# A transformer layer with routed experts on eight cores: loads in halves, turned products on other engines, routing weights in finer transfers, last down products tile by tile

### What is the reference?

```
x = layernorm(x + attention(x))     # 16 heads of 8 channels, rotary turn, causal softmax, projection
x = layernorm(x + ffn(x))

# attention: qkv = x @ Wqkv + bqkv; q = rope(q); k = rope(k)
#   rope: even' = even*cos - odd*sin;  odd' = even*sin + odd*cos
# ffn:
scores = softmax(x @ gate_w.T)                 # 16 experts in 4 groups
keep the 2 groups with the largest maximum, then the 4 best experts; c = their scores, else 0
a = silu(x @ w1[e]) * (x @ w3[e])              # e = 0..15, inner size 64
y = sum over e of c[e] * (a[e] @ w2[e])        # routed experts
z = (silu(x @ ws1) * (x @ ws3)) @ ws2          # shared expert, inner size 128
ffn = y + z
```

### What was edited?

- Opening: the small table is issued first, by SyncE; the first sequence's tokens and the near table are loaded in two halves of 64 partitions, one by each issuing queue, and `chooser` comes before `sin`. ScalarE's queue now has the two halves ahead of `wqk`.
- The first near k copy goes to VectorE, beside ScalarE's copy of q.
- Second sequence: the two turned products (`qs`, `ks`) are taken from PSUM by ScalarE with their bias (`take_opened`) and multiplied by the sine on GpSimd (`turn_second`); VectorE keeps the two others, now at two steps. Five zero products (`keep_warm`) stand at step -5, behind the wait for the first of these copies; all zero products read `nil`.
- The routing weights of both sequences come in parts of 1, 1, 2 and 4 chunks.
- The last three `down` products run tile by tile, statistics of each tile follow at once, the inverse deviations are made in two halves, and the stores of both sequences are four instead of three.

```diff
-ITEM_AFTER = {3: ("tc", 1), 5: ("td", 1), 11: ("y1", 0)}
+ITEM_AFTER = {3: [("tc", 1)], 5: [("td", 1)], 11: [("y1", 1), ("y1", 2), ("y1", 3)]}
...
-           18: [13, 14, 15, 16, 17]}
+           18: [13, 14]}
+TAIL = (15, 16, 17)
...
-WARM = 14
-CHOSEN_PARTS = [[(0, 4), (4, 8)], [(0, 1), (1, 3), (3, 8)]]
+WARM, WARM_AT = 14, {-5: 5}
+CHOSEN_PARTS = [[(0, 1), (1, 2), (2, 4), (4, 8)], [(0, 1), (1, 2), (2, 4), (4, 8)]]
...
-OPENING_AT = {-9: (0, "v"), -8: (1, "ks"), -7: (1, "q"), -6: (1, "qs"), -5: (1, "k"), -1: (1, "v")}
-ROPE_AT = -5
+OPENING_AT = {-9: (0, "v"), -8: (1, "ks"), -7: (1, "qs"), -6: (1, "q"), -5: (1, "k"), -3: (1, "v")}
+TAKE_AT = {-7: "ks", -6: "qs"}
+TURN_AT = {-7: "ks", -6: "qs"}
+ROPE_AT = {-6: "q", -5: "k"}
-COPY_V_AT = 0
+COPY_V_AT = -2
...
         @block.sync
-            sp.dma_start(xt[0][:, :], xt_in[:, 0:T]).then_inc(xt_loaded[0], 16)
-            sp.dma_start(near_table[:, :], near_in).then_inc(near_table_loaded, 16)
+            sp.dma_start(table[:, :], small_in).then_inc(small_loaded, 16)
+            sp.dma_start(xt[0][0:HALF, :], xt_in[0:HALF, 0:T]).then_inc(xt_loaded[0], 16)
+            sp.dma_start(near_table[0:HALF, :], near_in[0:HALF, :]).then_inc(near_table_loaded[0], 16)
...
+            def turn_second(name):
+                side = names.index(name) // 2
+                pool.wait_ge(taken, TAKEN_NO[name])
+                pool.wait_ge(roped_ready[side], 1)
+                nc.gpsimd.tensor_tensor(rope_sin[:, side, :], opened[:, side, :], sin[:, :], ALU.mult).then_inc(turned_ready[side], 1)
...
-            root(3, 2)
+            for half in range(2):
+                pool.wait_ge(spread_ready, 4 + half)
+                tiles = slice(2 * half, 2 * half + 2)
+                nc.gpsimd.tensor_tensor(rstd[2][:, tiles], var[:, tiles], minus_half[:, tiles], ALU.pow).then_inc(rstd_ready, 1)
...
         @block.scalar
-            act.dma_start(table[:, :], small_in).then_inc(small_loaded, 16)
+            act.dma_start(xt[0][HALF:P, :], xt_in[HALF:P, 0:T]).then_inc(xt_loaded[0], 16)
+            act.dma_start(near_table[HALF:P, :], near_in[HALF:P, :]).then_inc(near_table_loaded[1], 16)
             act.dma_start(wqk[:, :], wqk_in).then_inc(wqk_loaded, 16)
+            act.dma_start(chooser[:, :, :, :].rearrange("p n a m -> p (n a m)"), chooser_in.bitcast(BF16)).then_inc(chooser_loaded, 16)
             act.dma_start(sin[:, :], sin_in).then_inc(sin_loaded, 16)
-            act.dma_start(chooser[:, :, :, :].rearrange("p n a m -> p (n a m)"), chooser_in.bitcast(BF16)).then_inc(chooser_loaded, 16)
...
+            def take_opened(name):
+                act.wait_ge(opening_product, OPENING_NO[1, name])
+                i = names.index(name)
+                nc.scalar.activation(opened[:, i // 2, :], OPENING_BANK[1][name], ACT.Identity,
+                                     bias=bcol[:, i:i + 1]).then_inc(taken, 1)
...
         @block.tensor
+                if s in WARM_AT:
+                    pe.wait_ge(taken, TAKEN_NO["ks"])
+                    keep_warm(psO, WARM_AT[s])
...
+            for t in range(TT):
+                for m in TAIL:
+                    if t == 0:
+                        wait_hidden_values(pe, m)
+                    last = nc.tensor.matmul(y_tile(1, t), hidden_values(m)[:, P * t:P * t + P], w2c[:, columns(m)],
+                                            start=False, stop=(m == TAIL[-1]))
+                last.then_inc(tile_added, 1)
...
         @block.vector
             rope(0, 1)
+            dve.wait_ge(near_chosen, 2)
+            nc.vector.tensor_scalar(ks[0][:, 0, :], NEAR_BANK[0][1], ones_row, None, ALU.add).then_inc(near_copied_vector, 1)
             rope(0, 3)
...
-            for k in range(1, 4):
-                norm2(1, k)
-            for t in range(TT // 2, TT):
-                last = nc.vector.tensor_scalar(res[1][:, t, :], y_tile(1, t), mv[2][:, t, 0:1], rstd[2][:, t:t + 1],
-                                               ALU.subtract, ALU.mult)
-            last.then_inc(res_ready[1], 1)
+
+            def tail_statistics(half):
+                for t in (2 * half, 2 * half + 1):
+                    dve.wait_ge(tile_added, t + 1)
+                    own(nc.vector.bn_stats(st[:, t, :], y_tile(1, t)))
+                    own.wait()
+                    own(nc.vector.bn_aggr(mv[2][:, t, :], st[:, t, :]))
+                own.wait()
+                tiles = slice(2 * half, 2 * half + 2)
+                nc.vector.tensor_scalar(var[:, tiles], mv[2][:, tiles, 1], EPS, None, ALU.add).then_inc(spread_ready, 1)
+
+            tail_statistics(0)
+            tail_statistics(1)
+            dve.wait_ge(rstd_ready, 4)
+            nc.vector.scalar_tensor_tensor(out=shift[1][:, 0:2], in0=mv[2][:, 0:2, 0], scalar=-1.0, in1=rstd[2][:, 0:2],
+                                           op0=ALU.mult, op1=ALU.mult).then_inc(scales_ready, 1)
+            dve.wait_ge(rstd_ready, 5)
+            for t in (3, 2):
+                nc.vector.tensor_scalar(res[1][:, t, :], y_tile(1, t), mv[2][:, t, 0:1], rstd[2][:, t:t + 1],
+                                        ALU.subtract, ALU.mult).then_inc(res_ready[1], 1)
```

More of the change, by code:

```diff
@@ L80 @@
 ITEM_AT_STEP = item_table()
-ITEM_BETWEEN = {2: ("ta", 3), 3: ("tb", 1), 6: ("te", 1), 8: ("ct", 1)}
-ITEM_AFTER = {3: ("tc", 1), 5: ("td", 1), 11: ("y1", 0)}
+ITEM_BETWEEN = {2: [("ta", 3)], 3: [("tb", 1)], 6: [("te", 1)], 8: [("ct", 1)]}
+ITEM_AFTER = {3: [("tc", 1)], 5: [("td", 1)], 11: [("y1", 1), ("y1", 2), ("y1", 3)]}
 def items_of_chunk(n):
-    return [items[n] for items in (ITEM_BETWEEN, ITEM_AFTER) if n in items]
+    return ITEM_BETWEEN.get(n, []) + ITEM_AFTER.get(n, [])
 HIDDEN_AT_STEP = {37: 0, 39: 1}
@@ L156 @@
 XB_AT = {18: 0, 21: 1}
-OPENING_AT = {-9: (0, "v"), -8: (1, "ks"), -7: (1, "q"), -6: (1, "qs"), -5: (1, "k"), -1: (1, "v")}
-ROPE_AT = -5
+OPENING_AT = {-9: (0, "v"), -8: (1, "ks"), -7: (1, "qs"), -6: (1, "q"), -5: (1, "k"), -3: (1, "v")}
+TAKE_AT = {-7: "ks", -6: "qs"}
+TAKEN_NO = {name: n + 1 for n, name in enumerate(TAKE_AT.values())}
+TURN_AT = {-7: "ks", -6: "qs"}
+ROPE_AT = {-6: "q", -5: "k"}
 SPLIT_AT = {-3: (0, 0), -2: (1, 0), -1: (0, 1), 0: (1, 1), 1: (0, 2), 2: (1, 2)}
 ROUND_AT = {-2: (0, 0), -1: (1, 0), 0: (0, 1), 1: (1, 1)}
-COPY_V_AT = 0
+COPY_V_AT = -2
 SIDE_AT_STEP = {
@@ L227, in layer_kernel @@
         flat = probs[:, :, :, :].rearrange("p a u n -> p (a u) n")
-        noughts = flat[:, 0, 0:T // 2].bitcast(BF16)
         ot = sb("ot", [P, T])
@@ L274, in layer_kernel @@
             rest = early("rest", [P, 2, T])
+            opened = early("opened", [P, 2, T])
             parts = [early(f"parts{b}", [P, 2, SPLIT, T], BF16) for b in range(B)]
@@ L306, in layer_kernel @@
         OPENING_NO = {one: n + 1 for n, one in enumerate(((0, "q"), (0, "k"), (0, "qs"), (0, "ks"), (0, "v"), (1, "ks"),
-                                                          (1, "q"), (1, "qs"), (1, "k"), (1, "v")))}
+                                                          (1, "qs"), (1, "q"), (1, "k"), (1, "v")))}
         NEAR_BANK = [[psA[1][:, 0:T], psA[1][:, T:2 * T]], [psR[1][:, :], psR[0][:, :]]]
@@ L314, in layer_kernel @@
         sin_loaded = sem("sin_loaded")
-        near_table_loaded = sem("near_table_loaded")
+        near_table_loaded = [sem(f"near_table_loaded{half}") for half in range(2)]
         chooser_loaded = sem("chooser_loaded")
@@ L324, in layer_kernel @@
         w2_loaded = sem("w2_loaded")
-        noughts_ready = sem("noughts_ready")
+        nil_ready = sem("nil_ready")
         rows_clear = [sem(f"rows_clear{b}") for b in range(B)]
@@ L336, in layer_kernel @@
         near_copied = sem("near_copied")
+        near_copied_vector = sem("near_copied_vector")
+        taken = sem("taken")
+        turned_ready = [sem(f"turned_ready_{side}") for side in "qk"]
         rope_ready = [sem(f"rope_ready_{side}") for side in "qk"]
@@ L391, in y_tile @@
         def y_tile(b, t):
-            return psO[:, P * t:P * t + P] if b == 0 or t < 2 else ring_bank("y1", 0)[:, P * (t - 2):P * (t - 2) + P]
+            return psO[:, P * t:P * t + P] if b == 0 or t == 0 else ring_bank("y1", t)[:, 0:P]
         def hidden_values(m):
@@ L403, in split_add @@
         def split_add(engine, ops, b, side):
-            engine.wait_ge(rope_ready[side], 2 * (b + 1))
+            engine.wait_ge(rope_ready[side], 2 + b)
             if b:
+                engine.wait_ge(turned_ready[side], 1)
                 engine.wait_ge(part_ready[side][0], b)
@@ L484, in _ @@
             sp.dma_start(bp[:, :], bproj.rearrange("(a n) -> a n", a=1).broadcast_to([P, E])).then_inc(x_loaded, 16)
-            sp.wait_ge(rope_ready[0], 2 * B)
-            sp.wait_ge(rope_ready[1], 2 * B)
+            sp.wait_ge(rope_ready[0], 3)
+            sp.wait_ge(rope_ready[1], 3)
+            sp.wait_ge(turned_ready[0], 1)
+            sp.wait_ge(turned_ready[1], 1)
             sp.wait_ge(v_ready, B)
@@ L507, in _ @@
                         if b == 0:
```

(66 more changed lines are left out.)

### Where does the old version spend its time?

The page is one execution under the profiler, slowest core; times in us unless marked ns, Lnnn a source line. Parts: engine busy times, 40 slices in busy tenths (PEclk is TensorE's granted clock), DMA queues, the critical chain, the costliest instruction groups (busy, mean ns, idle before and its releaser), DMA issues.

```text
span 163.6 us, 3147 instructions; the slowest of 8 cores (157.6 to 163.6 us)
## 1 busy us (share of the span) xinstructions
PE 136.2 (83%) x1165; PEld 82.6 (51%) x1165; DVE 99.0 (61%) x205; ACT 79.1 (48%) x154; POOL 78.1 (48%) x130
## 2 busy tenths in 40 slices
PE   6986992878999999899868987963999979999850
PEld 2232531634535455346222443653979857887840
DVE  6099589858989898968912162430374825734631
ACT  0315702188878697887973368430027533173001
POOL 8603907359635458748894023006268060627011
PEclk9999599699999999999985599996599999999995
DMA  3970360100244613402300000189200006990002
GB/s 55 222 229 0 117 191 4 48 1 23 56 131 138 175 24 128 117 35 30 122 4 0 0 4 8 28 221 212 54 0 4 2 10 168 198 200 16 0 0 64
DMA packets 9616, 12.44 MB, mean 76 GB/s; under 512 B 1680, under 2 KB 6224, under 8 KB 9592
## 3 DMA queue, kind: packets, MB, share of 16 engines
q1 hardware_dynamic: 8176, 10.92, 26.4%
q10 hardware_dynamic: 1424, 1.31, 3.0%
HBM read 8.75 MB, written 0.59 MB: 57 GB/s over the span
## 4 chain that ended last, share of the span: by engine, by line
PE 48%; ACT 15%; DVE 13%; issue 11%; DMA 8%; POOL 3%; POOLq 1%; ACTq 0%; DVEq 0%
PE psO L946 9%; ACT probs L712 8%; PE psR L933 7%; PE psO L996 5%; DMA wqk<-in_wqk 5%; PE psR L774 4%; PE psA L896 4%; DMA qs<-mrows 3%; PE psA L903 3%; PE psA L763 2%; PE psA L765 2%; PE psA L764 2%; PE psR L996 2%; PE psR L854 2%; PE psR L769 1%
## 5 line engine op out<-in xcount | busy, mean ns | idle before, releaser
L712 ACT ACTIVATE probs<-psR 128x512 f32<-128x512 f32 x80 | 42.8, 604 | 20.1 <-PE psR L933 20.1
L555 POOL TENSOR_SCALAR_AFFINE_SELECT probs<-probs 128x512 f32<-128x512 f32 (+1 forms) x40 | 21.9, 548 | 27.6 <-ACT probs L712 26.5
L946 PE MATMUL psO<-probs,v 128*18 128x512 f32 (+3 forms) x256 | 24.8, 467 | 0.0
L733 ACT ACTIVATE silus<-psA 128x512 f32<-128x512 f32 x18 | 10.7, 598 | 27.5 <-PE psA L765 27.5
L933 PE MATMUL psR<-qs,ks 64*128 64x384 bf16 (+3 forms) x128 | 21.3, 319 | 3.0 <-ACT probs L712 2.3
L896 PE MATMUL psA<-ks,qs 64*128 64x128 bf16 (+3 forms) x128 | 20.2, 307 | 3.3 <-DVE mx L1063 1.5
L1063 DVE TENSOR_REDUCE mx<-psA 128x2 f32<-128x1024 f32 x16 | 19.6, 1223 | 3.3 <-PE psA L903 2.9
L996 PE MATMUL psO<-w2c,a 128*128 128x128 f32 x96 | 14.6, 293 | 5.9 <-POOL a L430 5.3
L903 PE MATMUL psA<-bits 64*128 64x64 bf16 (+1 forms) x256 | 18.0, 208 | 0.0
L933 PEld LDWEIGHTS psR<-qs,ks 64*128 64x128 bf16 x128 | 6.2, 95 | 23.4 <-ACT probs L712 10.8
L996 PEld LDWEIGHTS psO<-w2c,a 128*128 128x128 f32 x96 | 13.2, 203 | 7.6 <-POOL a L430 5.8
(11 more groups left out here) (150 smaller groups left out, 252.9 us busy)
## 6 DMA issues: line engine op xcount, KB each, us to landing
probs<-bounce_c SPq DMA_DIRECT2D x2, 640.0 KB, 9.1
qs<-parts SPq DMA_DIRECT2D x12, 96.0 KB, 2.2
a<-in_w SPq DMA_DIRECT2D x2, 576.0 KB, 4.0
qs<-bounce_c SPq DMA_DIRECT2D x2, 512.0 KB, 7.9
ks<-bounce_c SPq DMA_DIRECT2D x2, 512.0 KB, 11.4
ks<-parts SPq DMA_DIRECT2D x9, 96.0 KB, 2.2
w2c<-in_w SPq DMA_DIRECT2D x1, 576.0 KB, 4.1
xt<-in_xt SPq DMA_DIRECT2D x2, 256.0 KB, 7.7
```

The source lines that it names most:

```text
L555: nc.gpsimd.affine_select(out=at, in_=at, compare_op=ALU.is_ge, fill=0.0, base=0, pattern=pattern, channel_multiplier=-1).then_inc(causal_ ...
L712: nc.scalar.activation(probs[:, j % 2, 2 * u + half, :], ring_bank("b", 2 * s + half)[:, :], ACT.Exp, scale=SCALE).then_inc(ring_freed_act, 1)
L733: nc.scalar.activation(silus[n % S_BUFS], psA[n % 2][:, 0:T], ACT.Silu).then_inc(silu_ready, 1)
L946: last = nc.tensor.matmul(psO[32 * hq:32 * hq + TWO, P * kt:T], v[j // GROUPS][:, kt, 4 * (j % GROUPS) + hq, :], probs[:, j % 2, unit, at: ...
```

### What were the times without the change?

| | us |
|---|---|
| time, median of 2 runs | 165.39 (164.44 to 166.34) |
| the profiled execution's own time | 165.29 |
| its span on the slowest core (core 7) | 163.6 |
| TensorE (PE) busy | 136.2 (83%) |
| TensorE weight loads (PEld) busy | 82.6 (51%) |
| VectorE (DVE) busy | 99.0 (61%) |
| ScalarE (ACT) busy | 79.1 (48%) |
| GpSimd (POOL) busy | 78.1 (48%) |

### Faster or slower?

Run time went down by 5.7%.

The changed kernel takes 155.76 us (median of 11 runs, 154.26 to 157.07). Beside runs of the kernel before on the same chips the ratio is 0.9426, with a 95% interval of 0.9378 to 0.9474: 5.7% faster, which is 9.5 us of the 165.4 us. Runs in which the cores of one die showed a lower clock and took longer are left out of every ratio here.

A forecast was written before the change was run, and what follows sets the result against it. The prediction took the kernel around 110 us to be bound by the first sequence's routing weights; 6.5 us there, 1.2 at the end and 1.3 in the opening gave 9 us, 156.4 us, set at 157.2 for a next wait, between 154.0 and 161.5.

The forecast's parts named there:

- The wait for the weights: Around 110 us, first sequence's routing weights: one-chunk pieces remove 4.25 us idle and 2.5 us slow products; about 6.5 us gained.
- the slow products: TensorE's 5 to 6 us of slow running after the idle 4.25 us: about half, 2.5 us, would go away.
- The landing of the first piece: First sequence's routing weights: a 128 KB piece of one chunk lands in 2.9 us, at about 105.5 us.
- The feared other way: Small transfers queue, the stall moves to chunks 3 to 5, and late `wqk` delays the opening: about 164.5 us.
- The last stage: After the last product: one tile's statistics instead of four, one tile's result ahead of a store; about 1.2 us less.
- The opening: Kernel's start: VectorE gives away two products, copies run side by side, near table lands sooner; 1.3 us counted.
- VectorE's relief of two products: In the opening, VectorE gives away two products of 0.74 us each, part of the 1.3 us counted there.
- The 0.8 us taken off for a next wait: Allowance from 156.4 to 157.2 us for later pieces of the weights or GpSimd's 1.3 us per weighted chunk.

### Why was the prediction right, and where a step failed?

The main cause of the 9.5 us is one wait. The first sequence's routing weights were read back from DRAM four chunks at a time; GpSimd could not begin until 111.9 us, and TensorE, whose order is fixed, stood idle for 4.25 us before the first routed down product and ran slowly after it. With the wide first transfer put back alone the changed kernel took 162.1 us instead of 155.8 us, 6.1 us by the ratios (give or take 1.1); with the first sequence's fine transfers as the only change to the old kernel it took 159.95 us, 5.3 us less (interval 3.6 to 7.0). The prediction was 157.2 us, within 154.0 to 161.5 us, and 155.8 us was measured.

**The wait for the weights, forecast at 6.5 us: right.** It measured 6.1 us, as nearly all of the second sequence's chain hangs on it. Of its two terms the slow products were set too high: 2.5 us forecast, about 1.7 us found. With the wide transfer kept and zero products filling the wait, the granted clock from 110 to 115 us was 1.00 instead of 0.50 (the 2.4 GHz level instead of the 1.2 GHz level), the first eight down products took 1.16 instead of 2.07 us, and the stretch from the weights' arrival to the next residual sum shrank from 5.1 to 3.4 us; the kernel's time fell by 1.2 us by the ratios (give or take 1.6), and the middle of the eight cores' spans was shorter in every run (156.2 to 156.9 against 158.1 to 159.4 us). In the old kernel, too, the clock was 0.53 from 113 to 119 us, right after the idle time. The Trainium skill describes this in "TensorE: Matmul & The Clock Gate", section "HAM oscillation — how this bites in real kernels": a wait for a DMA can be long enough for the gate to throttle, and the next work then starts cold; the traces here agree. It costs the more since the work behind the wait is on the chain.

**The landing of the first piece, forecast 2.9 us after its issue: too early.** It took 4.35 us (98.99 to 103.34 us). The forecast took the landing of one transfer for that of the piece, which is two of them: the first landed in 3.0 us, as forecast, the second was issued 0.6 us later and took about 3.8 us. Why the second took longer was not tested. This cost nothing: the weighted chunk was ready at about 104.6 us and TensorE came to it at 105.52 us. The feared other way, a stall that only moves to chunks 3 to 5, didn't come: GpSimd waited for its third piece for 1.79 us, but the product that needed it had no wait.

**The last stage, forecast at 1.2 us: right.** With the old last stage put back alone the kernel took 157.9 us, 1.3 us more by the ratios (give or take 1.2), and the time from the last product to the end was 6.0 us there and 4.7 us in the changed kernel.

**The opening, forecast at 1.3 us: near in size, wrong in cause.** The failed step is that VectorE's relief of two products would bring it. With all four products of the second sequence's rotary turn back on VectorE, and the five zero products of the opening out, the kernel took 155.4 us, no different from 155.8 us, and the middle of its cores' spans was shorter (150.2 to 150.8 against 151.3 to 153.2 us); which of the two parts did that was not measured. What the step left out is the place of the second sequence's v product in TensorE's order. It stood just ahead of the first second scores, and the exponentials of attention began behind it. With it late again, and nothing else changed, the first exponential started 2.4 us later (31.57 against 29.18 us, from the same start of the reduction before it, at 25.59 us): by the one core whose clock stayed at 1.00 with the product late, about 0.9 us of that is the product itself and 1.5 us the granted clock, 0.50 there instead of 1.00. In the middle of the cores it started at 31.88 us, hardly sooner than the old kernel's 31.95 us, though two products were still off VectorE and the first loads still in halves. The kernel took 158.2 us, 1.7 us more by the ratios (give or take 1.8). The traces show the delay at the first exponential; that all of the 1.7 us comes from it is not shown. The prediction didn't name this product at all, so that its 1.3 us came near by luck: a gain that it counted was missing, and one that it left out took its place. In the changed kernel the first exponential came 2.8 us earlier in the middle of the cores, and the last one 2.5 us earlier.

**The 0.8 us taken off for a next wait: about that much was lost, elsewhere than said.** Not the later pieces or GpSimd's speed as such took it, but a collision. On core 7 a weighted product of VectorE, which the next down product waits for, took 1.41 us instead of 0.68 us, as a GpSimd product had begun just before it, and TensorE then stood idle for 0.80 us. This is read from the traces of both kernels; no run took it away.

The three parts that were put back one by one add up to 6.1 + 1.7 + 1.3 = 9.1 us of 9.5 us. Each of the three is uncertain by 1.1 to 1.8 us, so that a sum this close is partly luck. The rest, with the halved first loads and the second sequence's finer transfers in it, is smaller than these runs can tell apart.

### What carries over to other kernels?

When an engine with a fixed order waits for a transfer, look at the size of the first piece and not at the total: the same bytes in pieces of 1, 1, 2 and 4 removed a wait of 4.25 us and the slow products behind it. Count the slow products after the idle time as part of such a wait, but only those on the chain. Before moving work from a busy engine to an idle one, look in the fixed orders for a product that is needed late and stands ahead of one needed now; here its early place brought the first exponential 2.4 us forward, while two products taken off VectorE brought nothing that shows.

### What did the runs show of the hardware?

Where VectorE and GpSimd multiplied at the same time out of SBUF, the one that started second paid. Before, then after, on core 7 (VectorE and GpSimd doing the same kind of product, 128x512 from two f32 tiles):

```profile
148.10 0.68 DVE L430 TENSOR_TENSOR a<-probs 128x512 f32<-128x512 f32 x1
...
148.14 1.77 POOL L430 TENSOR_TENSOR a<-probs 128x512 f32<-128x512 f32 x1 [4.04 <-DMA probs<-bounce_c]
```

```profile
138.36 1.29 POOL L438 TENSOR_TENSOR a<-probs 128x512 f32<-128x512 f32 x1 [3.19 <-DMA probs<-bounce_c]
...
138.78 1.41 DVE L438 TENSOR_TENSOR a<-probs 128x512 f32<-128x512 f32 x1
...
140.25 0.49 PE L1037 MATMUL psO<-w2c,a 128*128 128x128 f32 x2 [0.80 <-DVE a L438]
```

Before, VectorE began 0.04 us ahead and kept its 0.68 us, while GpSimd took 1.77 instead of 1.29 us; after, GpSimd was first, kept its 1.29 us, and VectorE took twice its time. The Trainium skill states the rule in "SBUF — State Buffer", section "Who interferes with whom": a VectorE instruction with two SBUF inputs contends with a GpSimd instruction that reads SBUF, and the order of issue decides which is blocked. The two pairs above agree. Since VectorE's product was the one on the chain, an arrival of data 0.4 us ahead of VectorE's turn cost 0.7 us.

Small transfers of the weights are not as quick as their size suggests: 128 KB took 3.6 us in the median, 256 KB 5.2 us and 512 KB 8.6 us in the changed kernel, with each piece behind the others on one queue. What the queue and what the spreading over 64 partitions has in that was not taken apart.
